# Gathers of later tiles spread one to three behind each product, and the casts of a gathered tile moved up to three units later

## The chip, the cores and the metric

The kernel runs on one core of one Trainium2 chip. The metric is the device time of one execution in microseconds (us), lower is better. Before the change it is 1280.6 us, the median of three runs (1278.5 to 1282.85).

## The reference

A batch of 2048 rows has 32 categorical ids each. Every id picks a row of 16 numbers from its own table; three layers of a compressed interaction network and a small tower follow.

```
e = jnp.stack([tbl_0[ids[:, 0]], ..., tbl_31[ids[:, 31]]], axis=1)      # (2048, 32, 16)
x0 = xk = e
for W in (W0, W1, W2):                                                  # 32x32x64, 32x64x64, 32x64x64
    xk = relu(einsum('bmd,bhd,mhk->bkd', x0, xk, W))
    outs.append(sum(xk, axis=2))
h = concatenate([outs..., dense_ctx], axis=1)                           # (2048, 208)
h = maximum(h @ W_top1 + b_top1, 0)
h = maximum(h @ W_top2 + b_top2, 0)
y = h @ W_top3                                                          # (2048, 1)
```

## The kernel before, in words

**Tiles, pairs, blocks, units.** The 2048 rows are 16 tiles of 128. A tile becomes two pairs of blocks of 512 columns (a column is one row of the batch at one of the 16 positions), so there are 32 pairs and 64 blocks. The two large layers take a block in four units each: a unit has four of the sixteen row groups of x0. So there are 256 units for layer 1 and 256 for layer 2, and layer 2 runs six units behind (`OFF`). The loop of every engine goes over n = 0 to 261; at n it does unit n of layer 1 and unit n-6 of layer 2.

**One unit.** SP loads `kept` (rows of x0 broadcast over the partitions, 1 MB a unit, a ring of ten). VectorE multiplies it with the block's x1 or x2: `prod[1]` from `kept` and `xp` for layer 1, `prod[2]` from `kept` and `xe` for layer 2 (both L649). TensorE contracts each product in four steps (L775, `contract`), and the two layers' steps alternate. A layer 1 product has three buffers, a layer 2 product two. The semaphore `s_prod[l]` counts products, `s_done[l]` the units contracted.

**What makes a block's inputs.** GpSimd gathers a tile with 32 indirect DMAs, one for each table (`gather`, L293; two `emb` buffers). The gathered numbers are split into three bf16 parts: ScalarE casts the high part (`split_high`, L433), GpSimd subtracts it (`split_rest`, L300), ScalarE casts the middle (`split_mid`, L438), GpSimd subtracts again (`split_low`, L305). TensorE turns the parts (`turn`, L681) and ScalarE copies them to x0 (L442). Then five sums (L698, L705) alternate with five squares on ScalarE (L454) and five products with the first layer's weights (`l0_tile`, L729); ScalarE takes x1 from the result (`take_x1`, L467 and L468). x2 comes from layer 1's sums (`take_x2`, L487), x3 from layer 2's (`take_x3`, L504). GpSimd also adds up the outputs (`z12_pair` L312, `z12_fold`, `z3_pair` L332, `z3_fold`). In units 79 to 111, 143 to 175, 207 to 239 and 248 to 256 TensorE also computes pieces of the tower (L786, L795).

**What sets the order.** Nothing is scheduled by a planner: each engine's queue is written out in Python. Tables say at which place (n, i), unit n and step i of its four, TensorE and ScalarE do the turn, the sums, the squares and the take of x1 of a pair. For the second pair of tile 0 and the first pair of tile 1 the turn stands at (1, 3) and (11, 0); from pair 5 on at n mod 8 = 7. `SPLIT_AT[t]` gives the two values of n mod 16 at which ScalarE does `split_high` and `split_mid` of tile t (at i = 1, ahead of what else stands there); GpSimd does `split_rest` and `split_low` in the next n each. GpSimd's gathers are placed in its own loop by waits on `s_prod[1]`.

Of the kernel before, what the change touches and what calls it, by code (L numbers as in the profile page):

```python
# [14 lines left out]
B, M, D, K = 2048, 32, 16, 64  # L15
NB = 128
BT = B // NB
# [9 lines left out]
OFF = 6  # L27
LAST = UNITS + OFF
# [31 lines left out]

TURNS, SUMS, L0S, X1S = (places(table) for table in (TURN_AT, SUMS_AT, L0_AT, X1_AT))

SPLIT_AT = {1: (9, 10), 2: (4, 5)}
for later in range(3, BT):
    SPLIT_AT[later] = (1, 4)
PIECES = 9
GROUPS = [(0, 4), (4, 4), (8, 4), (12, 3), (15, 1)]
LAST_GROUP = len(GROUPS) - 1
# [24 lines left out]
def tower(nc, dense_t, ids, tables, w_top1, b_top1, w_top2, b_top2, w_top3, w0_pairs, w0_all, w1, w2,  # L93
          sel_sums, identity, x0_rows, out):
    with ExitStack() as ctx:
# [6 lines left out]
        def sem(name):  # L102
            return ctx.enter_context(nc.semaphore(name))
# [39 lines left out]
        at = 2 * (ST + 1) * K  # L143
# [38 lines left out]
        s_turn0 = sem("first_turned")  # L182
# [18 lines left out]
        s_prod = {1: sem("prod1_ready"), 2: sem("prod2_ready")}  # L201
        s_done = {1: sem("unit1_done"), 2: sem("unit2_done")}
        s_x = {1: sem("x1_ready"), 2: sem("x2_ready")}
# [80 lines left out]
        def _(pool):  # L284
            def gather(t, lo, hi):
                if lo == 0 and t == 2:
                    pool.wait_ge(s_high0, len(first_splits))
                    pool.wait_ge(s_rest0, len(first_splits))
                elif lo == 0 and t > 2:
                    pool.wait_ge(s_high, t - 2)  # L290
                    pool.wait_ge(s_rest, t - 2)
                for m in range(lo, hi):
                    pool.indirect_dma_start(  # L293
                        emb[t % 2][:, m, :], None, tables[m],
                        bass.IndirectOffsetOnAxis(ap=idx[:, t, m:m + 1].bitcast(U32), axis=0)
                    ).then_inc(s_early if t == 0 and m < EARLY else s_gather[t % 2], 16)

            def split_rest(t):
                pool.wait_ge(s_high, t)
                pool.tensor_tensor(rest[:, :, :], emb[t % 2][:, :, :].rearrange("p m d -> p d m"),  # L300
                                   parts[:, :, 0, :], ALU.subtract).then_inc(s_rest, 1)

            def split_low(t):
                pool.wait_ge(s_mid, t)
                pool.tensor_tensor(parts[:, :, 2, :], rest[:, :, :], parts[:, :, 1, :],  # L305
                                   ALU.subtract).then_inc(s_low, 1)

            def z12_pair(pair):
                a = 2 * (pair % 3)
                pool.wait_ge(s_xz[1], 2 * pair + 2)  # L310
                pool.wait_ge(s_xz[2], 2 * pair + 2)
                pool.tensor_tensor(zin[:, a, :], zin[:, a, :], zin[:, a + 1, :], ALU.add).then_inc(s_zp, 1)  # L312
# [16 lines left out]
            def z3_pair(pair):  # L329
                a = 2 * (pair % 2)  # L330
                pool.wait_ge(s_xz[3], 2 * pair + 2)
                pool.tensor_tensor(x3[:, a, :], x3[:, a, :], x3[:, a + 1, :], ALU.add).then_inc(s_z3p, 1)  # L332

            def z3_last_but_one():

                pool.wait_ge(s_z3p, PAIRS - 1)
                pool.wait_ge(s_xz[3], BLOCKS - 1)
                pool.tensor_tensor(x3[:, 0, :], x3[:, 0, :], x3[:, 2, :], ALU.add).then_inc(s_z3t, 1)
                pool.wait_ge(s_z3t, 2 * BT - 1)
                pool.tensor_tensor(x3[:, 0, 0:2 * NB], x3[:, 0, 0:2 * NB], x3[:, 0, 2 * NB:4 * NB],  # L340
                                   ALU.add).then_inc(s_z3t, 1)
                pool.wait_ge(s_z3t, 2 * BT)
                pool.tensor_tensor(x3[:, 0, 0:NB], x3[:, 0, 0:NB], x3[:, 0, NB:2 * NB], ALU.add).then_inc(s_z3t, 1)

            def z3_fold(t):
                pool.wait_ge(s_z3p, 2 * t + 2)
                pool.tensor_tensor(x3[:, 0, :], x3[:, 0, :], x3[:, 2, :], ALU.add).then_inc(s_z3t, 1)
                pool.wait_ge(s_z3t, 2 * t + 1)
                pool.tensor_tensor(x3[:, 0, 0:2 * NB], x3[:, 0, 0:2 * NB], x3[:, 0, 2 * NB:4 * NB],
                                   ALU.add).then_inc(s_z3t, 1)  # L350
                pool.wait_ge(s_z3t, 2 * t + 2)
                g = [i for i, (first, tiles) in enumerate(GROUPS) if first <= t < first + tiles][0]
                c = (t - GROUPS[g][0]) * NB
                if g >= 2:
                    pool.wait_ge(s_ev, 7 * (g - 2) + 4)
                pool.tensor_tensor(z3d[0:K, g % 2, c:c + NB], x3[:, 0, 0:NB], x3[:, 0, NB:2 * NB],
                                   ALU.add).then_inc(s_z3, 1)
# [2 lines left out]
            gather(0, 0, M)  # L360
            pool.wait_ge(s_ids, 16)

            for k, (ready, count) in enumerate(((s_turn0, 2), (s_x[1], 1), (s_prod[1], 4), (s_prod[1], 6))):
                pool.wait_ge(ready, count)
                gather(1, k * M // 4, (k + 1) * M // 4)

            split_rest(1)
            split_low(1)
            done = 0
            for n in range(10, LAST):  # L370
                t = n // 16 + 1
                if 2 <= t < BT and n % 16 == SPLIT_AT[t][0] + 1:
                    split_rest(t)
                if 2 <= t < BT and n % 16 == SPLIT_AT[t][1] + 1:
                    split_low(t)
                due = min(13 * (n - 9) // 4, M + 5 * (n - 19) // 2, M + 2 * (n - 5), M * (BT - 2))
                due = max(due, done)
                if due > done:
                    pool.wait_ge(s_prod[1], n)
                for k in range(done, due):  # L380
                    gather(2 + k // M, k % M, k % M + 1)
                done = due
                if n % 8 == 2:
                    z12_pair(n // 8 - 1)
                if n % 16 == 2 and n >= 18:
                    z12_fold(n // 16 - 1)
                if n % 8 == 7 and n >= 15 and n // 8 - 1 < PAIRS - 1:
                    z3_pair(n // 8 - 1)
                if n % 16 == 7 and n >= 23 and n // 16 - 1 < BT - 1:
                    z3_fold(n // 16 - 1)  # L390
            z3_last_but_one()


        @block.scalar
        def _(act):
# [34 lines left out]
            def split_high(t):  # L430
                tile0 = M - EARLY if t % 2 == 0 else M
                act.wait_ge(s_gather[t % 2], 16 * (tile0 + M * (t // 2)))
                nc.scalar.copy(parts[:, :, 0, :], emb[t % 2][:, :, :].rearrange("p m d -> p d m"))\  # L433
                    .then_inc(s_high, 1)
# [116 lines left out]
            for n in range(LAST):  # L551
                for i in range(GT):
                    t = n // 16 + 1
                    if i == 1 and t < BT and n % 16 == SPLIT_AT[t][0]:
                        split_high(t)
                    if i == 1 and t < BT and n % 16 == SPLIT_AT[t][1]:
                        split_mid(t)
# [385 lines left out]
```

## Time and profile before

| | |
|---|---|
| time, median of 3 runs | 1280.6 us (1278.5 to 1282.85) |
| span of the profiled execution | 1334.7 us |
| profiled span less the median | 54.1 us |
| TensorE busy | 1233.3 us, 92% |
| VectorE busy | 1150.9 us, 86% |
| GpSimd busy | 684.3 us, 51% (512 gathers: 485.9) |
| ScalarE busy | 517.9 us, 39% |
| DMA | 277.45 MB, 208 GB/s |

The profile has no time of its own beside its span. It describes one execution, which is 54.1 us longer than the median of the timed ones; that difference matters here, and the prediction comes back to it. Spans and durations below are those of the profiled execution. Busy TensorE time is modelled (a matmul's end is an estimate), so its share says little about how close it is to its peak.

### The profile page before, as it was taken

To read this page: it belongs to the slowest core of one execution; us is meant where nothing else is said; L and a number is where in the kernel's file an instruction comes from. 1 tells how busy PE (TensorE), PEld (TensorE's weight loads), DVE (VectorE), ACT (ScalarE), POOL (GpSimd) and SP (SyncE) were. 2 spreads that over 40 slices of the span, in tenths; PEclk is the share of its full clock that TensorE was granted. 3 is DMA by queue.
4 is the path that set the end of the run, shared out by engine and by line. 5 is a ranking of instruction groups with operands and counts; after the bars stand their busy time and mean duration, and the time that the engine had idled before them with its cause. 6 is when DMAs were issued, how large, how long until landed. Compare 5 with 4: busy or idle time off the path is not lost.

```text
span 1334.7 us, 16080 instructions
## 1 busy us (share of the span) xinstructions
PE 1233.3 (92%) x6140; PEld 507.4 (38%) x6140; DVE 1150.9 (86%) x534; ACT 517.9 (39%) x758; POOL 684.3 (51%) x705
## 2 busy tenths in 40 slices
PE   0779698999999999999999899999999999999998
PEld 0332233433444433333443333333444433333444
DVE  3259588989989899999998899999999999999994
ACT  0334143434434344444334344334434344434421
POOL 6553666674866556463745456374655652020201
PEclk9989899999999999999999999999999999999999
DMA  5348577997878788888899999999999988777850
GB/s 115 100 109 215 142 224 201 218 223 218 244 214 239 216 249 221 232 224 229 235 190 206 213 233 230 237 232 228 229 243 247 241 238 225 226 221 224 229 155 1
DMA packets 73547, 277.45 MB, mean 208 GB/s; under 512 B 29752, under 2 KB 38619, under 8 KB 41183
## 3 DMA queue, kind: packets, MB, share of 16 engines
q1 hardware_dynamic: 54324, 267.09, 77.3%
q0 software_dynamic: 16384, 4.23, 3.1%
q10 hardware_dynamic: 2762, 5.12, 1.5%
q8 instruction: 48, 0.79, 0.3%
q14 instruction: 29, 0.23, 0.1%
HBM read 272.15 MB, written 4.20 MB: 207 GB/s over the span
## 4 chain that ended last, share of the span: by engine, by line
PE 52%; DVE 15%; issue 12%; DMA 9%; another core or an unknown queue 4%; ACT 3%; POOL 2%; SPq 2%; DVEq 0%; ACTq 0%; POOLq 0%
PE accs L775 37%; DVE prod L649 15%; DMA kept<-x_rows 9%; PE acc L729 6%; PE wide L698 2%; POOL emb L293 2%; SPq L256 2%; PE xe L786 2%; PE xe L795 2%; ACT xe L487 1%; PE wide L681 1%; ACT sq L454 0%; PE accs L771 0%; ACT x3f L452 0%
## 5 line engine op out<-in xcount | busy, mean ns | idle before, releaser
L775 PE MATMUL accs<-prod,w2s 128*64 128x512 f32 x2016 | 950.6, 597 | 27.8 <-DVE prod L649 19.1
L775 PE MATMUL accs<-prod,w1s 128*64 128x512 f32 x2016 | 940.2, 596 | 0.0
L649 DVE TENSOR_TENSOR prod<-kept,xe 128x2048 f32<-128x2048 f32 x256 | 584.2, 2283 | 98.2 <-ACT xe L487 37.0
L293 POOL DMA_INDIRECT emb<-in_tbl,idx x512 | 485.9, 949 | 261.1 <-issue 123.0
L649 DVE TENSOR_TENSOR prod<-kept,xp 128x2048 f32<-128x2048 f32 x256 | 583.9, 2282 | 31.4 <-issue 13.8
L775 PEld LDWEIGHTS accs<-prod,w1s 128*64 128x64 f32 x2016 | 270.3, 137 | 266.4 <-issue 236.1
L775 PEld LDWEIGHTS accs<-prod,w2s 128*64 128x64 f32 x2016 | 266.1, 137 | 264.3 <-issue 185.0
L454 ACT ACTIVATE sq<-wide 128x1024 f32<-128x1024 f32 (+1 forms) x155 | 145.7, 940 | 310.4 <-PE wide L698 78.7
L729 PE MATMUL acc<-sq,u 128*64 128x512 f32 x640 | 234.1, 597 | 10.0 <-ACT sq L454 9.8
L698 PE MATMUL wide<-x,sums 128*64 128x512 bf16 x500 | 107.3, 384 | 11.7 <-issue 6.9
L332 POOL TENSOR_TENSOR x3f<-x3f 64x512 f32<-64x512 f32 x31 | 39.7, 1279 | 133.1 <-ACT x3f L504 132.9
L729 PEld LDWEIGHTS acc<-sq,u 128*64 128x64 f32 x640 | 67.4, 138 | 90.6 <-issue 71.9
L300 POOL TENSOR_TENSOR rest<-emb,parts 128x512 f32<-128x512 f32 x15 | 21.3, 1423 | 121.6 <-ACT parts L433 121.6
L487 ACT ACTIVATE xe<-accs 64x512 f32<-64x512 f32 (+1 forms) x130 | 73.1, 562 | 24.4 <-DVE prod L649 18.6
L312 POOL TENSOR_TENSOR zin<-zin 128x512 f32<-128x512 f32 x32 | 41.2, 1287 | 77.3 <-ACT zin L492 75.6
L504 ACT ACTIVATE x3f<-accs 64x512 f32<-64x512 f32 x63 | 37.5, 595 | 100.1 <-PE accs L775 74.9
L442 ACT CAST x<-wide 128x1024 bf16<-128x1024 f32 x31 | 31.4, 1012 | 103.2 <-PE wide L681 78.5
L698 PEld LDWEIGHTS wide<-x,sums 128*64 128x64 bf16 x500 | 39.9, 110 | 70.5 <-issue 59.5
L452 ACT COPY x3f<-wide 32x1024 f32<-32x1024 f32 x31 | 31.0, 1001 | 83.5 <-PE wide L698 57.6
L467 ACT ACTIVATE xp<-acc 64x512 f32<-64x512 f32 x64 | 36.4, 569 | 63.0 <-DVE prod L649 46.0
L842 PE MATMUL acc<-u 128*128 128x384 f32 x32 | 12.9, 564 | 35.6 <-DMA emb<-in_tbl,idx 35.6
L492 ACT ACTIVATE zin<-accs 64x512 f32<-64x512 f32 (+1 forms) x65 | 37.9, 584 | 1.6
(85 smaller groups left out, 463.1 us busy)
## 6 DMA issues: line engine op xcount, KB each, us to landing
kept<-x_rows SPq DMA_DIRECT2D x252, 512.0 KB
kept<-x_rows SPq DMA_DIRECT2D x504, 256.0 KB
emb<-in_tbl,idx POOLq DMA_INDIRECT x512
x_rows<-x3f ACTq DMA_DIRECT2D x31, 128.0 KB
prod<-in_w_all ACTq DMA_DIRECT2D x1, 512.0 KB, 6.2
w1s<-in_L_rec_W SPq DMA_DIRECT2D x4, 128.0 KB
w2s<-in_L_rec_W SPq DMA_DIRECT2D x4, 128.0 KB
wt<-in_W_top SPq DMA_DIRECT2D x1, 512.0 KB
```

The lines of the kernel that those rows point to most:

```text
L293: pool.indirect_dma_start(emb[t % 2][:, m, :], None, tables[m], bass.IndirectOffsetOnAxis(ap=idx[:, t, m:m + 1].bitcast(U32), axis=0)).the ...
L312: pool.tensor_tensor(zin[:, a, :], zin[:, a, :], zin[:, a + 1, :], ALU.add).then_inc(s_zp, 1)
L332: pool.tensor_tensor(x3[:, a, :], x3[:, a, :], x3[:, a + 1, :], ALU.add).then_inc(s_z3p, 1)
L454: nc.scalar.activation(sq[k % 2][:, 0:n, :], wide[:, 0:n, :], ACT.Square).then_inc(s_took, 1)
L467: nc.scalar.activation(xp[1][0:64, :], src, ACT.Relu)
L487: last = nc.scalar.activation(xp[2][64 * half:64 * half + 64, cols], bank, ACT.Relu)
L492: last = nc.scalar.activation(zin[64:128, s % 6, cols], bank, ACT.Relu)
L504: last = nc.scalar.activation(x3[:, s % 4, :], accs[64:128, s % 2, :], ACT.Relu)
L649: nc.vector.tensor_tensor(prod[layer][:, q % BUFS[layer], :, :], kept[:, q % KEPT, :, :], xp[layer][:, :].unsqueeze(1).to_broadcast([128, ...
L698: last = mm(bank[64 * c:64 * c + 64, :], sums[:, t, 64 * c:64 * c + 64], x0[p % 2][:, j, :], start=True, stop=True)
L729: last = mm(acc0[64 * j:64 * j + 64, :], w, squares, start=t == 0, stop=t == ST - 1)
L775: last = mm(accs[64 * (layer - 1):64 * layer, s % 2, :], wk[layer][:, t, :], prod[layer][:, q % BUFS[layer], i, :], start=t == 0, stop=t = ...
```

## The change

GpSimd's placing of the gathers is rewritten, and `SPLIT_AT` gets other numbers.

- Before, tile 1 was gathered in four bursts of eight: behind the first turn, behind the first x1, behind product 4 and behind product 6 of layer 1. From n = 10 the later tiles followed, some two to three a unit, all of a unit in one go behind `s_prod[1]` >= n; each later tile was complete one to twelve units ahead of its cast. `split_rest(1)` and `split_low(1)` stood straight behind tile 1's gathers.
- Now a table gives each n a number of gathers: 3 for n = 0 to 5, then 4, 5, 5, then 2 or 3, and 2 in the long run. Up to n = 5 all of them wait for product n of layer 1. From n = 6 half of them (rounded up) wait for that product, and the rest, issued last in the n, wait for product n-6 of layer 2. Nothing of tile 1 is issued before the first product. Tile 1 is complete behind n = 8, tile 2 behind n = 20, tile 3 behind n = 35, tile t from there on behind n = 16t - 13.
- The casts of tile 2 stand at n mod 16 = 5 and 6 (before 4 and 5), those of tiles 3 and on at 4 and 5 (before 1 and 4). Those of tile 1 stay at 9 and 10. GpSimd's two subtractions stay one n behind each; those of tile 1 now stand in the loop, at n = 10 and 11, behind that n's wait and first gathers.

No instruction is added or removed: 512 gathers, 15 tiles' splits and all arithmetic are the same.

```diff
-SPLIT_AT = {1: (9, 10), 2: (4, 5)}
+SPLIT_AT = {1: (9, 10), 2: (5, 6)}
 for later in range(3, BT):
-    SPLIT_AT[later] = (1, 4)
+    SPLIT_AT[later] = (4, 5)
+
+def gathers_at():
+    due = [0]
+    for n in range(LAST):
+        if n < 6:
+            rate = 3
+        elif n == 6:
+            rate = 4
+        elif n < 9:
+            rate = 5
+        elif n < 21:
+            rate = 3 if n % 3 else 2
+        elif n < 36:
+            rate = 3 if n % 8 == 5 else 2
+        else:
+            rate = 2
+        due.append(min(due[-1] + rate, M * (BT - 1)))
+    at = {}
+    for n in range(LAST):
+        half = (due[n] + due[n + 1] + 1) // 2 if n >= OFF else due[n + 1]
+        at[n] = (range(due[n], half), range(half, due[n + 1]))
+    return at
...
-            for k, (ready, count) in enumerate(((s_turn0, 2), (s_x[1], 1), (s_prod[1], 4), (s_prod[1], 6))):
-                pool.wait_ge(ready, count)
-                gather(1, k * M // 4, (k + 1) * M // 4)
-
-            split_rest(1)
-            split_low(1)
-            done = 0
-            for n in range(10, LAST):
+            pool.wait_ge(s_x[1], 1)
+            for n in range(LAST):
                 t = n // 16 + 1
-                if 2 <= t < BT and n % 16 == SPLIT_AT[t][0] + 1:
+                first, second = GATHERS_AT[n]
+                if len(first):
+                    pool.wait_ge(s_prod[1], n + 1)
+                for k in first:
+                    gather(1 + k // M, k % M, k % M + 1)
+                if t < BT and n % 16 == SPLIT_AT[t][0] + 1:
                     split_rest(t)
-                if 2 <= t < BT and n % 16 == SPLIT_AT[t][1] + 1:
+                if t < BT and n % 16 == SPLIT_AT[t][1] + 1:
                     split_low(t)
-                due = min(13 * (n - 9) // 4, M + 5 * (n - 19) // 2, M + 2 * (n - 5), M * (BT - 2))
-                due = max(due, done)
-                if due > done:
-                    pool.wait_ge(s_prod[1], n)
-                for k in range(done, due):
-                    gather(2 + k // M, k % M, k % M + 1)
-                done = due
-                if n % 8 == 2:
+                if n % 8 == 2 and n >= 10:
                     z12_pair(n // 8 - 1)
...
+                if len(second):
+                    pool.wait_ge(s_prod[2], n - OFF + 1)
+                for k in second:
+                    gather(1 + k // M, k % M, k % M + 1)
```

**GpSimd, end of tile 1's gathers, before.** `emb1` holds tile 1 and `emb0` tile 2; the row with `rest` as its output is `split_rest(1)`, the one with `middle_ready` is `split_low(1)`, the one on `zin` is the first `z12_pair`. The names in brackets are the semaphores waited for.

```order
L293 DMA emb1<-in_tbl_30,idx 128x16
L293 DMA emb1<-in_tbl_31,idx 128x16
L300 ISA
L300 TENSOR_TENSOR rest<-emb1,parts 128x512 [waits high_ready]
L305 TENSOR_TENSOR parts<-rest,parts 128x16x32 [waits middle_ready]
L293 DMA emb0<-in_tbl_0,idx 128x16 [waits first_rest_ready,first_high_ready,prod1_ready]
L293 DMA emb0<-in_tbl_1,idx 128x16
L293 DMA emb0<-in_tbl_2,idx 128x16
L312 TENSOR_TENSOR zin<-zin 128x512 [waits x2_taken,x1_taken]
```

**The same place now** (lines are 27 higher).

```order
L320 DMA emb1<-in_tbl_31,idx 128x16
L320 DMA emb0<-in_tbl_0,idx 128x16 [waits first_rest_ready,first_high_ready,prod1_ready]
L320 DMA emb0<-in_tbl_1,idx 128x16 [waits prod2_ready]
L320 DMA emb0<-in_tbl_2,idx 128x16 [waits prod1_ready]
L320 DMA emb0<-in_tbl_3,idx 128x16
L327 ISA
L327 TENSOR_TENSOR rest<-emb1,parts 128x512 [waits high_ready]
L339 TENSOR_TENSOR zin<-zin 128x512 [waits x2_taken,x1_taken]
L320 DMA emb0<-in_tbl_4,idx 128x16 [waits prod2_ready]
L320 DMA emb0<-in_tbl_5,idx 128x16 [waits prod1_ready]
L320 DMA emb0<-in_tbl_6,idx 128x16
L332 TENSOR_TENSOR parts<-rest,parts 128x16x32 [waits middle_ready]
```

Four gathers now stand ahead of `split_rest(1)`, and three more and the `z12_pair` between it and `split_low(1)`; before, both followed the last gather of tile 1 at once.

**ScalarE, a later odd-numbered tile (from n mod 16 = 1 to 6), before.** The casts of `emb` and of `rest` are `split_high` and `split_mid`; `sq` are the squares, `xe` and the `zin` behind it the take of x2, `x3f<-accs` the take of x3.

```order
L433 CAST parts<-emb1 128x16x32
L454 ACTIVATE sq0<-wide 128x1024
L504 ACTIVATE x3f<-accs 64x512
L467 ACTIVATE xp1<-acc0 64x512
L468 ACTIVATE xp1<-acc0 64x512
L474 ACTIVATE zin<-acc0 64x512
L454 ACTIVATE sq1<-wide 128x1024
L454 ACTIVATE sq0<-wide 128x1024
L438 CAST parts<-rest 128x16x32
L454 ACTIVATE sq1<-wide 128x512
L487 ACTIVATE xe<-accs 64x512 x2
L492 ACTIVATE zin<-accs 64x512
```

**The same stretch now** (lines are 23 higher).

```order
L477 ACTIVATE sq0<-wide 128x1024
L527 ACTIVATE x3f<-accs 64x512
L490 ACTIVATE xp1<-acc0 64x512
L491 ACTIVATE xp1<-acc0 64x512
L497 ACTIVATE zin<-acc0 64x512
L477 ACTIVATE sq1<-wide 128x1024
L477 ACTIVATE sq0<-wide 128x1024
L456 CAST parts<-emb1 128x16x32
L477 ACTIVATE sq1<-wide 128x512
L510 ACTIVATE xe<-accs 64x512 x2
L515 ACTIVATE zin<-accs 64x512
L461 CAST parts<-rest 128x16x32
```

The cast of the high part has taken the middle one's old place, between the fourth and the fifth square, and the middle one has moved behind the take of x2.

## Rows read from the trace of the kernel before

**Rows 1.** The page: span, busy time, share and instructions.

```profile
span 1334.7 us, 16080 instructions
PE 1233.3 (92%) x6140; PEld 507.4 (38%) x6140; DVE 1150.9 (86%) x534; ACT 517.9 (39%) x758; POOL 684.3 (51%) x705
```

**Rows 2.** Chain of waits: shares of the span.

```profile
PE 52%; DVE 15%; issue 12%; DMA 9%; another core or an unknown queue 4%; ACT 3%; POOL 2%; SPq 2%; DVEq 0%; ACTq 0%; POOLq 0%
```

**Rows 3.** Chain of waits, pieces: start us, length us, what.

```profile
57.61 4.32 another core or an unknown queue
71.97 7.01 another core or an unknown queue
...
81.75 4.29 another core or an unknown queue
...
136.99 12.95 another core or an unknown queue
```

**Rows 4.** VectorE, two periods of eight units: start, length, what, idle before, releaser.

```profile
389.44 2.28 DVE L649 TENSOR_TENSOR prod<-kept,xp 128x2048 f32<-128x2048 f32 x1
...
411.42 2.28 DVE L649 TENSOR_TENSOR prod<-kept,xp 128x2048 f32<-128x2048 f32 x1
...
423.76 2.29 DVE L649 TENSOR_TENSOR prod<-kept,xe 128x2048 f32<-128x2048 f32 x1 [1.27 <-ACT xe L487]
425.97 2.28 DVE L649 TENSOR_TENSOR prod<-kept,xp 128x2048 f32<-128x2048 f32 x1
...
579.48 2.28 DVE L649 TENSOR_TENSOR prod<-kept,xp 128x2048 f32<-128x2048 f32 x1
...
617.59 2.28 DVE L649 TENSOR_TENSOR prod<-kept,xp 128x2048 f32<-128x2048 f32 x1
```

**Rows 5.** VectorE at the start and the end of the units.

```profile
63.13 6.68 DVE L649 TENSOR_TENSOR prod<-kept,xp 128x2048 f32<-128x2048 f32 x3 [3.78 <-ACT xp L468]
...
95.36 2.29 DVE L649 TENSOR_TENSOR prod<-kept,xe 128x2048 f32<-128x2048 f32 x1 [4.64 <-issue]
...
103.22 2.29 DVE L649 TENSOR_TENSOR prod<-kept,xp 128x2048 f32<-128x2048 f32 x1 [1.18 <-ACT xp L468]
...
153.87 2.29 DVE L649 TENSOR_TENSOR prod<-kept,xp 128x2048 f32<-128x2048 f32 x1 [1.54 <-ACT xp L468]
...
1297.06 2.28 DVE L649 TENSOR_TENSOR prod<-kept,xp 128x2048 f32<-128x2048 f32 x1
```

**Rows 6.** GpSimd, tile 1.

```profile
58.64 0.94 POOL L293 DMA_INDIRECT emb<-in_tbl,idx  x1 [0.30 <-issue]
63.37 0.95 POOL L293 DMA_INDIRECT emb<-in_tbl,idx  x1 [3.79 <-ACT xp L468]
...
97.54 0.95 POOL L293 DMA_INDIRECT emb<-in_tbl,idx  x1 [0.30 <-issue]
115.14 1.41 POOL L300 TENSOR_TENSOR rest<-emb,parts 128x512 f32<-128x512 f32 x1 [16.66 <-ACT parts L433]
121.04 1.16 POOL L305 TENSOR_TENSOR parts<-rest,parts 128x512 bf16<-128x512 f32 x1 [4.49 <-ACT parts L438]
...
125.81 1.30 POOL L312 TENSOR_TENSOR zin<-zin 128x512 f32<-128x512 f32 x1
```

**Rows 7.** TensorE: the turn of tile 1, and the last product with the first layer's weights.

```profile
122.25 0.62 PE L681 MATMUL wide<-ident_b,parts 128*128 128x128 bf16 x8 [0.23 <-POOL parts L305]
...
140.29 0.59 PE L775 MATMUL accs<-prod,w2s 128*64 128x512 f32 x1
150.67 1.12 PE L729 MATMUL acc<-sq,u 128*64 128x512 f32 x2 [9.79 <-ACT sq L454]
```

**Rows 8.** Sums of a stretch: us, busy by engine, PEclk, DMA share, GB/s.

```profile
63.00:68.00 5.00, 4.03 (x22) 1.96 (x24) 4.87 (x3) 3.98 (x9) 3.72 (x4) 0.66 1.00 275
```

**Rows 9.** ScalarE around the fourth and fifth square of a pair.

```profile
418.31 1.03 ACT L454 ACTIVATE sq<-wide 128x1024 f32<-128x1024 f32 x1 [3.76 <-issue]
...
421.96 0.60 ACT L454 ACTIVATE sq<-wide 128x512 f32<-128x512 f32 x1 [2.12 <-PE wide L705]
```

More of the change, by code:

```diff
@@ L61 @@
 TURNS, SUMS, L0S, X1S = (places(table) for table in (TURN_AT, SUMS_AT, L0_AT, X1_AT))
-SPLIT_AT = {1: (9, 10), 2: (4, 5)}
+SPLIT_AT = {1: (9, 10), 2: (5, 6)}
 for later in range(3, BT):
-    SPLIT_AT[later] = (1, 4)
+    SPLIT_AT[later] = (4, 5)
[20 more added lines that the diff above has]
+    return at
+GATHERS_AT = gathers_at()
 PIECES = 9
```

## The prediction

> **What bounds the kernel now.** I read the page first, then the chain of waits, then VectorE's timeline, and only then GpSimd's. The page has TensorE at 92% and VectorE at 86% [rows 1]; the reader is to see that GpSimd, which the change moves, is busy 51% and can matter only where somebody waits for it. The chain puts 52% on TensorE and 15% on VectorE, and 4% on "another core or an unknown queue" [rows 2]; with one core and no such queue that is time in which nothing visible ran.
>
> VectorE's timeline shows a rhythm. Eight units take 36.53 us (389.44 to 425.97): sixteen products 2.20 apart are 35.2, and once in eight units it waits 1.27 for the take of x2 [rows 4]. In the stretches with pieces of the tower eight units take 38.11 (579.48 to 617.59) [rows 4], and there TensorE sets the pace. Three groups of four such periods are 12 slow ones. No gather stands in either rhythm.
>
> The rhythm tells what the profiled execution would take undisturbed. Unit 8 starts at 103.22 [rows 5]. The 31 periods up to unit 256 are 19 x 36.53 + 12 x 38.11 = 1151.4, so unit 256 would be due at 1254.6. Unit 255 started at 1297.06 [rows 5], so unit 256 was due at 1301.5: 46.9 us were lost. Of these 3.4 are a true dependence at unit 16 (below); the largest lump is an unexplained stand of 12.95 at 136.99 [rows 3]. Before unit 8 there are two more, 7.01 and 4.29 [rows 3]; I estimate that about 9 of these 11.3 would vanish with them, since ScalarE's copy and take of x1 have to run somewhere in them. Undisturbed the execution would thus take about 1334.7 - 43.5 - 9 = 1282, and the timed median is 1280.6. I conclude that the timed runs hold hardly any of these stands. The sum is therefore made twice, against the profile's own 1334.7 and against 1280.6.
>
> **Part 1: tile 1's gathers later.** A gather takes 0.95 and the next starts 0.30 later, 1.25 each [rows 6]. Before, the first burst had ended at 59.6 and the last at 98.5 (58.64 and 97.54 plus their lengths) [rows 6], so that the cast, the subtraction (115.14, 1.41) and the second one (121.04, 1.16) found their data there, and the turn began at 122.25, 0.23 after TensorE could have taken it [rows 6, 7].
>
> Now the third and fourth gather of n = 6 wait for the first layer 2 product, which ended at 97.65 (95.36 plus 2.29) [rows 5]. By then 20 are out. From there GpSimd has in a row, ahead of the end of `split_low(1)`: 12 more gathers of tile 1, 2 of n = 9, 2 of n = 10, `split_rest` 1.41, the first `z12_pair` 1.30, 1 gather, 2 gathers of n = 11, `split_low` 1.16. That is 19 x 1.25 + 3.87 = 27.6, and 97.65 + 27.6 = 125.3 against 122.2 before: the turn is **3.1 us late** in the profiled timeline. Products don't hold it up, as they come every 4.40 and each unit's gathers take up to 6.25.
>
> In an undisturbed timeline it is worse, since the units of the start come 9 earlier and GpSimd's queue doesn't shrink. It can start at 65.4 (first product, 63.13 plus 2.29 [rows 5]) and has 39 gathers and the same 3.87: 65.4 + 48.75 + 3.87 = 118.0, where the turn before would be at 122.25 - 9 = 113.2: **4.8 us late**. The lower bound is 0: if GpSimd issues in 0.95 rather than 1.25 when not profiled, 65.4 + 37.1 + 3.87 = 106.4, and the products alone decide.
>
> Does the delay reach the end? From the turn at 122.25 to 140.9 TensorE works through all steps of units 11 to 14 (140.29 is the last matmul before the stand) [rows 7], and behind them comes the product that completes x1 of unit 16, by its place at about 141.1 to 142.2. With two takes of 0.57 that is 143.3, while VectorE would be free at 139.9 (the pattern of 2.20 carried on past the stand): unit 16, which in the trace starts at 153.87 [rows 5], would still wait 3.4 for TensorE. The stretch is TensorE's, so a late turn moves unit 16 by its full size, and from there VectorE's rhythm carries it to the end. If the wait is long enough the clock adds to it: behind the stand of 4.32 at 57.61 [rows 3] the five microseconds from 63 have a granted clock of 0.66 [rows 8], which is 3.4 us at 1.2 instead of 2.4 GHz, and costs 1.7. I take 4.8 for part 1, bounds 0 and 6.5.
>
> **Part 2: no gathers beside the first turn and rows.** What is hidden there stays hidden: TensorE and ScalarE build the first rows, and GpSimd has nothing that they need. Taken as 0. It gains only if the bursts cause the stands, which is the first rival.
>
> **Part 3: gathers behind single products.** The same 512 instructions of 0.95, none longer. It costs nothing while each tile lands before its cast. Tile t's last gather now waits for the second product of n mod 16 = 3, which ends as unit 4's product begins (411.42 [rows 4] stands for such a unit), and with GpSimd's fold of 3.8 in unit 2 ahead of it it ends some 3.7 later, at 415.1. The cast of 1.08 stands between the fourth square (over at 419.34) and the fifth (421.96) [rows 9]. So it has 5.8 us to land before the fifth square moves. Taken as 0; the bound above is the second rival.
>
> Here a rule of the Trainium skill speaks for the change. The row first: a gather of tile 1 beside VectorE's products takes 0.95 (97.54), one beside none 0.94 (58.64) [rows 6]. The page "SBUF — State Buffer", section "SBUF: two separate sides", says that GpSimd can't write a gather's descriptors while VectorE holds the shared port in a two-port mode. By that rule a gather placed behind a product would be faster and the spreading a gain; by the row there is nothing to win, and the sum has 0.
>
> **Part 4: the casts.** `split_high` moves into a gap of 2.6 us (419.34 to 421.96 [rows 9]) and needs 1.08; `split_mid` (0.61) moves behind the take of x2 and so leaves the path to the 1.27 wait. `split_low` then ends about 4 us before TensorE reaches the turn at n mod 8 = 7. Each is 0; if `split_high` didn't fit, it would cost 1.08 in each of 13 tiles.
>
> **Sum.** 4.8 + 0 + 0 + 0. Timed: 1280.6 + 4.8 = 1285.4, and I say **1285.4 us**. In a profile as disturbed as this one it would be 1334.7 + 3.1.
>
> **Rivals.**
>
> *The stands are caused by bursts of gathers, and the timed runs have them too (faster).* For: the stand at 136.99 lies in a run of sixteen gathers that catches up behind `split_low(1)`, the one at 57.61 at the end of the first burst [rows 3]. The new order has no catching up, and nothing before 65.4. Against: later bursts of eight have no stand, the start still issues 12 to 18 gathers without a break, and the sums above leave no room for stands in the timed runs. Price: 4.32 and 12.95 go [rows 3], 6.5 comes: -10.8, 1269.8. It decides from the point where a timed run holds more than 6.5 us of such stands. The skill's page "NOTIFIC — the notification-queue block", section "Overflow: three behaviours, one of which stalls the engine", has the block's inner pipeline push back on its producers rather than lose a record, which could make the stands a matter of profiling alone. No row here shows it; it would favour my forecast.
>
> *The last gather lands too late for its cast (slower by more).* Where the DMA queues are full a landing could take over 5.8. At 7, say, each of 13 tiles loses 1.2: 15.6 and part 1's 4.8 give 1301. Only part of the tiles meets full queues; a half gives 1293. Against: the cast has 5.8, and the gathers now come singly.
>
> *It does nothing.* GpSimd is quicker unprofiled, or the late turn is caught up: 1280.6, from 1277 to 1284.
>
> **Chances.** Late turn, 1281 to 1288: 0.48. Stands gone: 0.30. Late landing: 0.07. Nothing: 0.15. A measurement of this kernel can tell about 0.3%, 3.8 us, from no change. The late turn gives slower in 0.36 and same in 0.12; the stands faster in 0.27, same in 0.03. So faster 0.27, same 0.30, slower 0.43. The range goes from 1269, where the stands are gone, to 1290; the likeliest case has 1281 to 1288.
>
> **What would show it.** Part 1: the turn of tile 1 (L681's form on `wide`) preceded by an idle TensorE that ends with GpSimd's subtraction, three or more microseconds long. Part 3: ScalarE's cast of `emb` waiting for a DMA in tiles 2 and on would show it wrong. Part 4: periods of 36.53 and 38.11 unchanged show it right. The first rival shows as a chain with far less unknown time and a timed gain. I am wrong if the timed runs get faster: then the step that failed is that they hold no stands.

## The result, and the profile after

The changed kernel takes **1289.11 us** (median of 4 runs, 1287.85 to 1291.7); the kernel before took 1281.72 beside it (4 runs, 1278.5 to 1282.92). The ratio is 1.0063, interval 1.0034 to 1.0093: slower by 7.4 us. I had said 1285.4, in 1269 to 1290, and slower as the likeliest. The side and the range held, and so did the place, tile 1's late turn; but 1289.11 lies above the 1281 to 1288 that I had named for this case, 0.9 us inside the range. The size didn't hold: the late turn costs 14 us instead of 4.8, and edits that I had priced at nothing give nearly 5 back.

The page of the kernel after, beside [rows 1] (span, busy time of each engine) and [rows 2] (the chain's shares):

```profile
span 1287.1 us, 16080 instructions
PE 1218.7 (95%) x6140; PEld 515.8 (40%) x6140; DVE 1147.7 (89%) x534; ACT 518.8 (40%) x758; POOL 684.4 (53%) x705
...
PE 61%; DVE 17%; issue 11%; POOL 5%; DMA 3%; ACT 2%; SPq 0%; ACTq 0%; POOLq 0%; DVEq 0%
```

The same 16080 instructions, and this span is 47.6 us *shorter* than the 1334.7 of [rows 1], while the timed runs are slower. The unknown 4% of [rows 2] is gone from the chain. This execution took 1288.89 by its own time, 1.8 above its span. So the profile of before can't be subtracted from this one; a second profile of the unchanged kernel was needed (experiment 1).

GpSimd's timeline of the kernel after around the end of tile 1 (start, length, what, idle before it and who ended that):

```profile
100.04 0.95 POOL L320 DMA_INDIRECT emb<-in_tbl,idx  x1 [0.30 <-issue]
...
105.05 0.94 POOL L320 DMA_INDIRECT emb<-in_tbl,idx  x1 [0.30 <-issue]
110.02 1.39 POOL L327 TENSOR_TENSOR rest<-emb,parts 128x512 f32<-128x512 f32 x1 [4.02 <-ACT parts L456]
111.36 1.27 POOL L339 TENSOR_TENSOR zin<-zin 128x512 f32<-128x512 f32 x1
112.78 0.96 POOL L320 DMA_INDIRECT emb<-in_tbl,idx  x1
114.04 0.95 POOL L320 DMA_INDIRECT emb<-in_tbl,idx  x1 [0.30 <-DVE prod L672]
115.30 0.95 POOL L320 DMA_INDIRECT emb<-in_tbl,idx  x1 [0.30 <-issue]
116.25 1.18 POOL L332 TENSOR_TENSOR parts<-rest,parts 128x512 bf16<-128x512 f32 x1
```

Against [rows 6] the first subtraction has lost its slack: before, it followed 16.66 us of idle time behind the last gather; now GpSimd waits 4.02 for ScalarE's cast, and three gathers stand between the two subtractions. ScalarE (first two rows) and TensorE (last row) of the same kernel:

```profile
96.70 0.59 ACT L515 ACTIVATE zin<-accs 64x512 f32<-64x512 f32 x1
108.89 1.04 ACT L456 CAST parts<-emb 128x512 bf16<-128x512 f32 x1 [11.60 <-DMA emb<-in_tbl,idx]
...
117.49 1.03 PE L704 MATMUL wide<-ident_b,parts 128*128 128x128 bf16 x8 [12.13 <-POOL parts L332]
```

ScalarE stands 11.60 at the cast for a gather to land. The chain of waits of this kernel says which one and how long it took:

```profile
100.04 8.83 DMA emb<-in_tbl,idx
```

It is the last gather of tile 1. It was issued from 100.04 to 100.99, and tile 1 was complete at 108.87, 8.8 behind the start of that issue (7.9 behind its end). The page has a line on the time from the start of an issue to its landing:

```profile
emb<-in_tbl,idx POOLq DMA_INDIRECT x512, 2.9
```

The 2.9 is a median, but not of all 512. Only 24 gathers, all of tile 0, have a landing in this trace; asked for 55 us and on, the same view gives none for its 480 gathers. The 2.9 is thus the figure of the first 35 us, ahead of the first row load (53.80), and no measure of what comes behind.

TensorE then begins the turn after 12.13 us of idle time, against 0.23 in [rows 7]. What it does next shows in three windows of the kernel after (length; busy us and count of PE, PEld, DVE, ACT, POOL; granted clock, DMA share, GB/s):

```profile
75.00:108.00 33.00, 28.14 (x119) 10.22 (x116) 24.41 (x12) 8.20 (x15) 23.64 (x25) 1.00 1.02 230
108.00:122.00 14.00, 4.51 (x18) 1.83 (x20) 6.68 (x3) 4.80 (x7) 10.14 (x10) 0.51 0.32 70
118.00:123.00 5.00, 5.00 (x21) 1.74 (x21) 0.45 (x1) 1.43 (x2) 3.78 (x5) 0.61 0.06 5
```

The first shows what the late gather stood beside: DMA share 1.02, all of the core's DMA engines full, nearly all of it row loads, at 230 GB/s. The second has a clock of 0.51, nearly all of it at 1.2 GHz instead of 2.4: TensorE stood from 105.36 to 117.49, and the clock fell within that time. The third has 0.61 while TensorE works without a break. VectorE shows the consequences:

```profile
58.18 8.92 DVE L672 TENSOR_TENSOR prod<-kept,xp 128x2048 f32<-128x2048 f32 x4 [2.04 <-ACT xp L491]
...
111.76 2.29 DVE L672 TENSOR_TENSOR prod<-kept,xp 128x2048 f32<-128x2048 f32 x1 [7.54 <-ACT xp L491]
...
123.43 2.29 DVE L672 TENSOR_TENSOR prod<-kept,xe 128x2048 f32<-128x2048 f32 x1 [4.98 <-PE accs L798]
...
139.63 2.29 DVE L672 TENSOR_TENSOR prod<-kept,xp 128x2048 f32<-128x2048 f32 x1 [2.30 <-ACT xp L491]
...
245.63 2.28 DVE L672 TENSOR_TENSOR prod<-kept,xp 128x2048 f32<-128x2048 f32 x1
...
282.15 2.28 DVE L672 TENSOR_TENSOR prod<-kept,xp 128x2048 f32<-128x2048 f32 x1
```

The first product starts at 58.18, against 63.13 in [rows 5]; unit 16 starts at 139.63, 81.45 behind it. From there the rhythm is that of [rows 4]: eight units in 36.52 (245.63 to 282.15).

### The profile page after: what moved, and what is told of

The parts are those of the page before. It is cut to its first block, busy times and chain, and to the rows that moved or that the text cites. A ratio compares the mean times of both kernels' runs of the same rounds, so it can differ in the third digit from the quotient of the medians.

```text
span 1287.1 us, 16080 instructions
## 1 busy us (share of the span) xinstructions
PE 1218.7 (95%) x6140; PEld 515.8 (40%) x6140; DVE 1147.7 (89%) x534; ACT 518.8 (40%) x758; POOL 684.4 (53%) x705
## 4 chain that ended last, share of the span: by engine, by line
PE 61%; DVE 17%; issue 11%; POOL 5%; DMA 3%; ACT 2%; SPq 0%; ACTq 0%; POOLq 0%; DVEq 0%
PE accs L798 44%; DVE prod L672 17%; PE acc L752 8%; POOL emb L320 4%; PE wide L721 3%; PE xe L809 2%; PE xe L818 2%; DMA emb<-in_tbl,idx 1%; DMA kept<-x_rows 1%; ACT xe L510 1%; PE acc L865 1%; PE wide L704 1%; PE xe L828 0%; DMA idx<-in_ids 0%; PE wide L728 0%
## 5 line engine op out<-in xcount | busy, mean ns | idle before, releaser
L359 POOL TENSOR_TENSOR x3f<-x3f 64x512 f32<-64x512 f32 x31 | 39.9, 1287 | 65.2 <-ACT x3f L527 64.7
```

## The experiments

Each kernel was timed beside runs of the kernel before, and is compared with those. Times to the turn and to unit 16 are counted from the first product of VectorE, since its start moves by some microseconds between executions.

**1. The kernel before, profiled again** (no edit).

> The kernel before once more, for a second profile. Late-turn theory (the 7.4 us are the late turn of tile 1, and the stands of the first profile are an accident of that one execution): the span is the timed 1281.7 less about 2, some 1280, there is no unexplained stand over 2 us behind unit 8, and the turn of tile 1 comes about 5.8 us behind the start of unit 11, near 105 to 107 us. Rival (gather bursts cause the stands): they are there again at about the same places, and the span is over 1310.

One run: 1292.99 us, beside 1280.6 (12 runs, 1279.33 to 1284.77) for the same kernel. Its span is 1291.2 where some 1280 were expected: this execution is itself 8 us above the slowest of the twelve timed ones, so it probably loses more in its later part than a usual run does. Its start is undisturbed: the chain has no unknown time, and unit 8 starts 28.38 behind the first product, as in the kernel after (28.37). TensorE's first row of the turn, then VectorE's unit 16:

```profile
105.58 0.62 PE L681 MATMUL wide<-ident_b,parts 128*128 128x128 bf16 x8 [0.23 <-POOL parts L305]
```

```profile
125.64 2.29 DVE L649 TENSOR_TENSOR prod<-kept,xp 128x2048 f32<-128x2048 f32 x1 [2.30 <-ACT xp L468]
...
157.46 2.29 DVE L649 TENSOR_TENSOR prod<-kept,xe 128x2048 f32<-128x2048 f32 x1 [3.16 <-ACT xe L487]
...
473.54 2.29 DVE L649 TENSOR_TENSOR prod<-kept,xp 128x2048 f32<-128x2048 f32 x1 [1.58 <-DMA kept<-x_rows]
```

The turn is 47.40 and unit 16 67.46 behind the first product (58.18), against 59.31 and 81.45 in the kernel after: **14.0 us at unit 16** are the late turn's. But there are two losses of the old order that the first profile had hidden. In unit 22 (157.46) VectorE waits 3.16 where the rhythm has 1.27: ScalarE's cast of tile 2 had to wait for its gathers.

```profile
154.70 1.06 ACT L433 CAST parts<-emb 128x512 bf16<-128x512 f32 x1 [3.56 <-DMA emb<-in_tbl,idx]
```

And from 430 to 563 VectorE waits again and again for its kept rows; the waits of this profile (us in total, times, longest) and one window (columns as above):

```profile
DVE prod L649 <- DMA kept<-x_rows: 15.5, 19, 1.6
```

```profile
461.00:500.00 39.00, 36.51 (x172) 13.31 (x172) 30.53 (x14) 13.60 (x19) 15.39 (x16) 1.00 1.03 194
```

The DMA engines are full and move 194 GB/s. What the row waits cost shows in the time from unit 24 to unit 255: 1086.8 here (164.06 to 1250.86), 1073.9 in the kernel after. So some 13 us were lost, less than the 15.5 waited, as a wait for rows takes the place of some of the rhythm's waits for x2.

**2. Tile 1 as before, all else as after.** The four bursts and both subtractions of tile 1 stand ahead of the loop again:

```diff
-            pool.wait_ge(s_x[1], 1)
-            for n in range(LAST):
+            for k, (ready, count) in enumerate(((s_turn0, 2), (s_x[1], 1), (s_prod[1], 4), (s_prod[1], 6))):
+                pool.wait_ge(ready, count)
+                gather(1, k * M // 4, (k + 1) * M // 4)
+            split_rest(1)
+            split_low(1)
+            for n in range(9, LAST):
...
-                if t < BT and n % 16 == SPLIT_AT[t][0] + 1:
+                if 2 <= t < BT and n % 16 == SPLIT_AT[t][0] + 1:
...
```

> The changed kernel with tile 1 alone put back: its four bursts of eight and its two subtractions straight behind them, as before; tiles 2 to 15 by the new table, new cast places. Late-turn theory: the whole loss goes, 1281.7 us within 2. Rival (the later tiles, gathered just in time, cost it): still 1287 to 1289. If both have a part, in between, and the profile shows casts of tiles 2 and 3 that wait for a DMA.

1275.81 us (1274.37 to 1276.92), ratio 0.9954 (0.9939 to 0.997): **faster than before by 4.8**, where no difference to before was expected. The kernel after was slower by 7.4 than the runs of before beside it, so the placing of tile 1 is worth 12.2 by the times. Turn at 47.4 with 0.23 of idle time, unit 16 at 67.46. So tile 1 holds the whole slowdown, and parts 3 and 4 together are a gain. Its window that answers to the one of experiment 1:

```profile
457.00:495.00 38.00, 38.00 (x192) 13.62 (x190) 35.32 (x17) 15.85 (x23) 20.07 (x22) 1.00 0.79 226
```

226 GB/s at a share of 0.79, TensorE busy throughout, and in the whole profile no wait for a kept row. The bursts of eight are in this kernel, and it has no stand: the first rival is wrong as far as bursts go.

**3. Tile 1 late, all else as before.** The table issues tile 1's 32 gathers in n < 9, and the subtractions follow them directly:

```diff
-            for k, (ready, count) in enumerate(((s_turn0, 2), (s_x[1], 1), (s_prod[1], 4), (s_prod[1], 6))):
-                pool.wait_ge(ready, count)
-                gather(1, k * M // 4, (k + 1) * M // 4)
+            pool.wait_ge(s_x[1], 1)
+            for n in range(9):
+                first, second = GATHERS_AT[n]
+                pool.wait_ge(s_prod[1], n + 1)
+                for k in first:
+                    gather(1, k, k + 1)
+                if len(second):
+                    pool.wait_ge(s_prod[2], n - OFF + 1)
+                for k in second:
+                    gather(1, k, k + 1)
```

> The kernel before with tile 1's gathers alone placed by the new table (none before the first product, complete behind unit 8); the subtractions straight behind them, tiles 2 and on as before. Late-turn theory: most of the loss comes, less what GpSimd's seven gathers and the z12 addition ahead of the second subtraction cost (about 3 to 4 us of lateness): 1284.5 to 1287. Rival (later tiles): 1281.7, no change.

1288.29 us (1285.46 to 1290.65), ratio 1.0052 (1.0033 to 1.007): +7.7, more than the 1287 expected at most. The turn waits 4.53 and comes at 51.71, unit 16 at 74.34, 6.9 later than in experiment 1. Tile 1's timing alone makes the kernel slower. The cast waits for the last gather here too:

```profile
105.62 1.04 ACT L465 CAST parts<-emb 128x512 bf16<-128x512 f32 x1 [7.45 <-DMA emb<-in_tbl,idx]
```

With nothing between the subtractions the turn starts 5.2 behind this cast (110.77); in the kernel after it is 8.6. The gathers and the addition between them thus cost 3.4, and this tile's last gather, started at 100.92, landed 4.7 later instead of 8.8.

**4. The cast of tile 1 one unit later,** behind the takes of x1 that it had held up. GpSimd's first subtraction moves with it, so that both stand at n = 11 with nothing between them:

```diff
-SPLIT_AT = {1: (9, 10), 2: (5, 6)}
+SPLIT_AT = {1: (10, 10), 2: (5, 6)}
```

> The changed kernel with tile 1's high cast moved on ScalarE from (9, 1) to (10, 1), behind the takes of x3 and x1 of unit 10, and its middle cast in the same place; GpSimd's two subtractions both at n = 11. VectorE's wait for x1 before unit 12 (7.54 us) should be gone. The cast still waits for the last gather (108.9), and the turn comes at about 113.3 instead of 117.5, since no gathers stand between the subtractions. Theory 'the turn sets the end': 4 us less than the changed kernel, 1285 us. Rival 'the x1 held up behind the waiting cast sets it': the whole 7.5, 1281.6.

1285.46 us (1285.06 to 1289.15), beside 1280.29 (35 runs), ratio 1.0039 (1.0018 to 1.0061). VectorE's stand of 7.54 is gone, but it only moves: the turn still waits, for the same subtraction.

```profile
113.90 1.04 PE L704 MATMUL wide<-ident_b,parts 128*128 128x128 bf16 x8 [8.91 <-POOL parts L332]
```

```profile
108.17 2.28 DVE L672 TENSOR_TENSOR prod<-kept,xp 128x2048 f32<-128x2048 f32 x1
119.72 2.29 DVE L672 TENSOR_TENSOR prod<-kept,xe 128x2048 f32<-128x2048 f32 x1 [9.27 <-PE accs L798]
```

Turn 56.08, unit 16 78.10: the 3.4 won at unit 16 are the 3.2 by which the turn is earlier. The turn is earlier because GpSimd no longer stands waiting for the cast: it issues gathers up to the first subtraction, and the second follows it. The held-up take is not what sets the end; the turn is.

**5. Tile 1's subtractions ahead of the gathers of their unit:**

```diff
+                if n == 10:
+                    split_rest(1)
+                if n == 11:
+                    split_low(1)
                 first, second = GATHERS_AT[n]
...
```

> The changed kernel with tile 1's two subtractions moved ahead of that unit's wait and gathers at n = 10 and 11. In the profile of the changed kernel the middle cast was over at 112.74 and the second subtraction began at 116.25, 3.5 us later, with the turn right behind it. Late-turn theory: the turn comes 3 to 3.5 us earlier and so does everything, 1285.5 to 1286.5. Rival (unit 12's x1, held up behind the cast on ScalarE, sets the loss, or the later tiles): no change, 1289.

1287.26 us (1283.6 to 1291.3), beside 1280.6, ratio 1.0045 (1.0028 to 1.0062). The turn comes at 57.48 after 10.31 of idle time, 1.8 earlier than in the kernel after (3 to 3.5 were expected), and unit 16 at 78.95.

```profile
106.95 1.04 ACT L460 CAST parts<-emb 128x512 bf16<-128x512 f32 x1 [9.84 <-DMA emb<-in_tbl,idx]
114.27 1.16 POOL L332 TENSOR_TENSOR parts<-rest,parts 128x512 bf16<-128x512 f32 x1
```

The cast starts 48.95 behind the first product instead of 50.71: the 1.8 are an earlier landing in this execution. From the cast to the turn it takes 8.5, against 8.6. The edit gave nothing there, because three gathers and the addition still stand between the two subtractions; only their order changed. So this experiment doesn't tell what those gathers cost. Experiment 3 does.

**6. Only the first burst back** (eight gathers beside the first turn, the rest by the table):

```diff
+            pool.wait_ge(s_turn0, 2)
+            gather(1, 0, M // 4)
...
-                    gather(1 + k // M, k % M, k % M + 1)
+                    if k >= M // 4:
+                        gather(1 + k // M, k % M, k % M + 1)
```

> The changed kernel with the first eight gathers of tile 1 put back to their old place behind the first turn; the other 24 and all later ones by the new table. GpSimd then has 24 gathers in a row from about 65 us, tile 1 is out at 95 instead of 101 and lands at about 101, and the turn is near 111 instead of 117.5. Late-turn theory: 6 to 7 us less, 1282 to 1283.5. Rival (gathers beside the first turn and rows disturb TensorE and ScalarE there, which is what their removal was to cure): the first product comes later than 58.5 and the total stays at or over 1287.

1281.99 us (1279.69 to 1296.68), beside 1280.29, ratio 1.0014 (0.9986 to 1.0041): no difference to before that can be measured. Turn 50.37 after 3.20 of idle time, unit 16 72.06. Eight gathers fewer behind the products win 9.4 us at unit 16, which is about their own 10.0 (8 times 1.25).

**7. Only the casts moved** (with GpSimd's subtractions one n behind them), the old order of gathers:

```diff
-SPLIT_AT = {1: (9, 10), 2: (4, 5)}
+SPLIT_AT = {1: (9, 10), 2: (5, 6)}
...
-    SPLIT_AT[later] = (1, 4)
+    SPLIT_AT[later] = (4, 5)
```

> The kernel before with the new cast places alone. Its second profile has VectorE wait 3.16 instead of 1.27 in unit 22, behind a cast of tile 2 that waited 3.56 for its gathers; one unit later it shouldn't. Theory 'of the 4.8 us that the later tiles' part gains, 1.9 are that cast and the rest is in the gathers': 1278.7. Rival (all of it is the casts' places): 1275.8. Rival (none of it): 1280.6.

1278.04 us (1274.23 to 1285.58), beside 1280.29, ratio 0.9977 (0.9953 to 1.0). Tile 2's cast finds its data; unit 22 has its 1.27. That is 1.9 us in the profile and 2.3 in the times, at the edge of what they can tell.

**8. Only the halves:** a unit's gathers are split and the second half waits for the layer 2 product, with the old amounts and the old casts:

```diff
-                for k in range(done, due):
+                half = (done + due + 1) // 2
+                for k in range(done, half):
                     gather(2 + k // M, k % M, k % M + 1)
...
+                if due > half:
+                    pool.wait_ge(s_prod[2], n - OFF)
+                for k in range(half, due):
+                    gather(2 + k // M, k % M, k % M + 1)
```

> The kernel before with nothing changed but that of each unit's gathers from n = 10 on the second half is issued last in that unit and waits for the layer 2 product. Number and due time of the gathers stay. Theory 'two or three gathers in a row slow the row loads down, single ones don't' (the stretches where VectorE waits for the rows, in units 88 to 105 of the second profile of before): 1277.5, with no waits for rows behind unit 80. Rival (those stretches are accidents, or come with something else): 1280.6, or a little over it since tile 2 is complete later.

1279.73 us (1276.86 to 1287.83), beside 1280.29, ratio 0.9994 (0.997 to 1.0018): no difference that can be measured. It isn't a clean zero: tile 2 is complete later, and in unit 22 VectorE waits 5.54, 2.4 more than in experiment 1, which can hide a gain of that size. (The profiled execution took 1284.09.) Its profile still waits for kept rows:

```profile
DVE prod L654 <- DMA kept<-x_rows: 5.1, 10, 1.5
```

**9. The new table without halves:** experiment 2 with

```diff
-        half = (due[n] + due[n + 1] + 1) // 2 if n >= OFF else due[n + 1]
+        half = due[n + 1]
```

> The kernel with tile 1 in bursts and the rest by the new table (1275.8 us), but with all gathers of a unit in a row behind the layer 1 product, none held for the layer 2 product. In five profiles of kernels with the new table VectorE waited 0.0 to 0.5 us for rows behind unit 24, in five with the old due times 1.3 to 21.6, and splitting alone (1279.7) didn't help. Theory 'the even rate of two a unit, just in time, is what keeps the rows on time': still 1275.8, row waits under 1 us. Rival 'it takes both, rate and halves': 1278, with row waits of several us.

1276.1 us (1274.37 to 1282.62), beside 1281.42 (23 runs, 1276.4 to 1285.17), ratio 0.9966 (0.9948 to 0.9983). The same as with halves, and no wait for a kept row. What gains beside the casts is the rest of the table, not its halves. The table also waits for one product more than the old order (n + 1 for n) and puts a unit's gathers ahead of its subtractions; no run separates these from its amounts.

**10. Experiment 2 again, in 12 runs:**

> The version that beat both kernels (tile 1 gathered in its four old bursts with its subtractions straight behind, tiles 2 to 15 by the new table, new cast places), once more beside the kernel before. Theory: 1275.8 within 1, 0.3 to 0.5% under the kernel before in the same call, no row waits. Rival (the first figure was a lucky set): within 0.3% of the kernel before.

1275.75 us (1274.4 to 1278.34), beside the same 1281.42, ratio 0.9959 (0.9944 to 0.9974). The gain stands, and this version beats both kernels.

## Why the prediction was right, and where its sizes were wrong

All executions in one table, in us. The turn and unit 16 are counted from the first product; the wait in unit 22 is VectorE's, ahead of the layer 2 product; the row waits are the sum of VectorE's waits for `kept`.

| kernel | turn | idle before it | unit 16 | wait in unit 22 | row waits | unit 24 to 255 |
|---|---|---|---|---|---|---|
| before, first profile | 59.12 | 0.23 | 90.74 | 1.27 | 8.2 | 1101.2 |
| before, again (exp. 1) | 47.40 | 0.23 | 67.46 | 3.16 | 15.5 | 1086.8 |
| tile 1 as before (2) | 47.40 | 0.23 | 67.46 | 1.27 | 0 | 1073.3 |
| the same, without halves (9) | 47.40 | 0.23 | 67.45 | 1.27 | 0 | 1073.8 |
| as (2), again (10) | 47.40 | 0.23 | 67.45 | 1.27 | 0 | 1073.2 |
| casts only (7) | 47.40 | 0.23 | 67.45 | 1.27 | 0.7 | 1074.2 |
| halves only (8) | 47.40 | 0.23 | 67.45 | 5.54 | 5.1 | 1078.4 |
| first burst back (6) | 50.37 | 3.20 | 72.06 | 1.27 | 0 | 1073.2 |
| only tile 1 late (3) | 51.71 | 4.53 | 74.34 | 3.66 | 6.2 | 1074.3 |
| cast a unit later (4) | 56.08 | 8.91 | 78.10 | 1.27 | 0 | 1073.3 |
| subtractions first (5) | 57.48 | 10.31 | 78.95 | 1.27 | 0 | 1073.3 |
| after | 59.31 | 12.13 | 81.45 | 1.27 | 0.5 | 1073.9 |

**"The timed runs hold hardly any of these stands": right.** All profiles but the first have none of them, the six others with the old bursts among them; their spans lie within 3 us of their own times, and the kernel with the old bursts is the fastest. The first rival was worth 0.30 to me and is refuted. What made the 54 us of that one execution stays open. I had read the unknown time as time in which nothing visible ran; that was wrong. In the longest piece, 136.99 to 149.94, TensorE works until 140.9 and GpSimd issues gathers until 147.0; what stands is ScalarE's square, and the profile doesn't name what ended its wait.

**"A late turn moves unit 16 by its full size": right, and shown.** In five kernels the turn is late by 3.0, 4.3, 8.7, 10.1 and 11.9, and unit 16 by 4.6, 6.9, 10.6, 11.5 and 14.0: always by the full size and 1.4 to 2.6 more. In experiment 1, with no late turn, unit 16 waits 2.30 for its x1, where I had 3.4.

**"4.8 us late": the term that was mis-sized; it measured 14.0.** Three things make the 9.2:

- *The turn of before was placed too late*: 2.7. I had it at 50.1 behind the first product (113.2 less 63.1), and it comes at 47.4. I had estimated that 9 us of the early stands would vanish; it was 11.7 (59.12 less 47.40).
- *A gather was given no time to land*: 4.4. I had `split_low` end 54.9 behind the first product; it ended at 59.25. The pace was right: 1.25 per gather, and the last gather of tile 1 was out at 42.8 where I had 42.3. But tile 1 was complete only 8.8 behind the start of that gather. I had weighed a late landing as a rival for tiles 2 and on, where it hardly happens, and not in tile 1, where I had myself taken the slack away. GpSimd's wait of 4.02 for the cast is this term, as near as a row can show it. Such landings aren't new, they were only hidden: in experiment 1's trace the last landing of tile 1 is at 94.40, 7.2 behind its last gather's start (87.17), and the cast starts at 97.32. They also vary: with all 32 gathers behind the first product it took 4.7 (3), 4.8 (4), 7.2 (5) and 8.8 (after).
- *The clock*: 2.1, unit 16's extra beyond the turn (14.0 less 11.9). In the rows L704's eight matmuls take 1.03 instead of 0.62. In the 7 us from the turn the granted clock is 0.69 in the kernel after, so 2.2 us of full clock are missing; in experiments 3, 4, 5 and 6 it is 0.56, 0.71, 0.78 and 0.76, which makes 3.1, 2.0, 1.5 and 1.7, beside extras of 2.6, 2.0, 1.4 and 1.6. The bound of 6.5 had 1.7 for it; I had left it out of the value taken, as the wait looked short.

**Parts 2, 3 and 4 "taken as 0": together they are -4.8** (experiment 2; -5.7 in experiment 10). Part 4 is the surer share: the cast of tile 2 waited 3.56 in the old order, the first profile doesn't show it (1.27 in unit 22), probably because GpSimd went on issuing gathers during the stand of 12.95 at 136.99 [rows 3] and so gained a lead, and moving it gives 1.9 in the profile and 2.3 in the times. The interval of that run reaches 1.0, so the share isn't firm. The rest, some 2.5, goes with the table (9), whose halves add nothing, and with the waits for kept rows: all 5 profiles with the old amounts have some (8.2, 15.5, 6.2, 0.7, 5.1), and the 7 with the new ones have 0 to 0.5. That is a correlation over 12 executions, and the sum of the waits isn't what they cost: the 6.2 of experiment 3 lengthen the way from unit 24 to 255 by 1.0. Why the old amounts bring stretches in which full DMA engines move 194 GB/s instead of 230 isn't shown.

**"The last gather lands too late" for tiles 2 and on: nearly nothing.** In the kernel after, the cast waits in three of 15 tiles (its own rows: idle us and times before the cast):

```profile
L456 ACT CAST parts<-emb x15: 1043/1074/1092, 108.9 to 1132.9; 128x512 bf16<-128x512 f32 x15
...
  DMA emb<-in_tbl,idx: 15.1, 3
```

11.60 of the 15.1 are tile 1's; the other two have 1.93 and 1.56. Twelve have none, and the cast fits ahead of the fifth square as I had it in part 3:

```profile
311.01 1.02 ACT L477 ACTIVATE sq<-wide 128x1024 f32<-128x1024 f32 x1 [3.76 <-PE wide L721]
311.94 1.08 ACT L456 CAST parts<-emb 128x512 bf16<-128x512 f32 x1
314.66 0.60 ACT L477 ACTIVATE sq<-wide 128x512 f32<-128x512 f32 x1 [1.65 <-PE wide L728]
```

**The sum as measured:** 14.0 for tile 1 less 4.8 is 9.2, against 7.4 timed (4.4 to 11.9 by the ratio's interval). My 1285.4 was nearer than its parts deserved, since two errors of opposite sign offset each other.

The Trainium skill's page "DMA: Bandwidth & Descriptors", section "Anatomy of one DMA — SWDGE (gpsimd) path", gives a DMA issued from GpSimd about 2.0 us of fixed time, and its bytes' time on top. The 2.9 above, of gathers at the start, is near it; the 8.8 that decided here are not. By that rule, as an estimate, the cast would have come some 6.8 us earlier (8.8 less 2.0), at about 102, and GpSimd, which issued gathers until 106, would not have waited for it.

Part 3 applied the Trainium skill's rule on VectorE's two-port modes ("SBUF — State Buffer", section "SBUF: two separate sides") to these products, and that was a mistake: the same section says that `tensor_tensor`, their operation, has no two-port mode. So the rule never spoke for the change, and the rows agree, with a gather of 0.95 beside a product and 0.94 beside none [rows 6].

## What to carry to other kernels

When work is spread "just in time", its last piece has no slack: count its landing from its last issue, by rows of that stretch, and not by a median on the page, which can come from the first gathers alone. A step that comes once (tile 1) and one that comes fourteen times need separate prices; here they had opposite signs, and the version that keeps the one and undoes the other is faster than both. And a profile whose span is far above the timed median hides losses as well as inventing them: profile the unchanged kernel twice before subtracting.

## What the runs showed of the hardware

- Gathers at the start landed 2.9 us after their start in the median. Tile 1's last one took 8.8 in the kernel after, where the DMA share was 1.02 from 75 to 108, and 7.2 in experiment 1.
- In experiment 1's trace GpSimd's DMA queue has 32 packets for each gather. Taken in the order of the gathers, the last packet ends 2.0 to 2.2 us after the start of those begun from 48.3 to 52.1 (DMA share 0.17 from 48 to 54), but 6.9 to 7.5 after the start of those begun from 57.1 to 63.4 (share 1.03 from 56 to 66). Why tile 1's last landing varies from 4.7 to 8.8 between executions with the same gathers isn't shown.
- The same share near 1 can stand for very different traffic: 230 GB/s (75 to 108 in the kernel after) or 194 (461 to 500 in experiment 1). Of these two stretches only the second has waits of VectorE for rows.
- TensorE stood for 12.13 us, from 105.36 to 117.49; its granted clock was 0.51 from 108 to 122 us. In experiment 6 it stood for 3.20, and the 7 us from the turn had 0.76.
- One execution of the kernel before took 54 us longer than the timed runs, with waits of up to 12.95 in its chain whose end the profile puts down to nothing known; none of the 11 later profiles has such pieces.
